# Graph attention on one core: prologue order, pieces of x, and the closing quarters rearranged

**Trace summary.** One profiled execution on the slowest core, in us unless ns is written; L12 is line 12 of the kernel. 1 busy time (PEld: TensorE's weight loads), 2 busy tenths in 40 slices (PEclk: granted clock), 3 DMA queues, 4 the chain that ended last, 5 costly groups with the idle time before them and its releaser, 6 DMA issues.

```text
span 206.9 us, 5892 instructions
## 1 busy us (share of the span) xinstructions
PE 195.0 (94%) x2251; PEld 179.0 (86%) x2251; DVE 191.8 (93%) x301; ACT 169.5 (82%) x273; POOL 18.7 (9%) x42
## 2 busy tenths in 40 slices
PE   6879899999999799999999999999999999999990
PEld 6769789999889699999999899999998999999980
DVE  1889999999999999999999799999996999999974
ACT  2367979999999889999565899999465999996652
POOL 1585012000000000001000000010000000010033
PEclk9999999999999999999999999999999999999997
DMA  6999977999999999999999999999999999997002
GB/s 149 370 418 418 419 291 253 389 392 399 415 420 412 420 416 422 416 418 416 329 401 419 417 420 420 420 420 373 360 418 419 420 421 420 420 418 195 1 0 103
DMA packets 20642, 74.83 MB, mean 362 GB/s; under 512 B 2436, under 2 KB 2704, under 8 KB 20368
## 3 DMA queue, kind: packets, MB, share of 16 engines
q1 hardware_dynamic: 19440, 69.74, 83.8%
q0 software_dynamic: 752, 4.73, 7.8%
q10 hardware_dynamic: 432, 0.13, 0.3%
HBM read 72.48 MB, written 3.68 MB: 368 GB/s over the span
## 4 chain that ended last, share of the span: by engine, by line
PE 66%; DVE 12%; DMA 9%; ACT 6%; issue 3%; POOL 2%; SPq 0%; DVEq 0%; POOLq 0%
PE ps L434 40%; PE ps L437 21%; DMA ring<-in_adjT 6%; DVE w L808 6%; PE ps L399 3%; ACT junk L557 3%; DMA xs<-in_x 3%; DVE gs L815 2%; POOL w L317 1%; ACT gs L547 1%; PE ps L362 1%; DVE acc L848 1%; ACT w L530 1%; PE ps L436 1%; DVE res L898 1%
## 5 line engine op out<-in xcount | busy, mean ns | idle before, releaser
L434 PE MATMUL ps<-gs,w 128*128 128x258 f16 x1024 | 173.7, 273 | 1.6 <-DVE acc L848 1.1
L437 PE MATMUL ps<-gs,w 128*128 128x129 f16 x1024 | 172.9, 220 | 0.0
L808 DVE SCALAR_TENSOR_TENSOR w<-cp,cqp,ring 128x1024 f32<-128x1024 f32 (+1 forms) x124 | 151.5, 1275 | 0.7 <-PE ps L437 0.5
L557 ACT ACTIVATE junk<-ring 128x2048 bf16<-128x2048 int32 x64 | 121.5, 1899 | 11.3 <-issue 10.0
L434 PEld LDWEIGHTS ps<-gs,w 128*128 128x128 f16 x1024 | 99.9, 98 | 15.7 <-DVE w L808 1.3
L437 PEld LDWEIGHTS ps<-gs,w 128*128 128x128 f16 x1024 | 100.0, 98 | 0.5
L332 POOL DMA_DIRECT2D out<-en x3 | 2.6, 879 | 147.4 <-DVEq L866 147.4
L557 ACT ACTIVATION_READ_ACCUMULATOR junk<-ring (+1 forms) x64 | 12.0, 187 | 0.0
L701 DVE BATCH_NORM_STATS2 bst<-xs 128x6 f32<-128x128 f32 x32 | 6.9, 277 | 4.7 <-DMA xs<-in_x 4.7
L547 ACT ACTIVATE gs<-hs,vf 128x129 f16<-128x129 f32 x32 | 11.2, 392 | 0.0
L815 DVE SCALAR_TENSOR_TENSOR gs<-hs,vf,gs 128x129 f16<-128x129 f32 x32 | 10.9, 344 | 0.0
(11 more groups left out here) (81 smaller groups left out, 73.3 us busy)
## 6 DMA issues: line engine op xcount, KB each, us to landing
ring<-in_adjT SPq DMA_DIRECT2D x128, 512.0 KB, 14.8
xs<-in_x SPq DMA_DIRECT2D x3, 512.0 KB, 6.4
cp<-c_scratch POOLq DMA_DIRECT2D x1, 1536.0 KB, 9.4
out<-in_x POOLq DMA_DIRECT2D x1, 1536.0 KB, 14.5
out<-en POOLq DMA_DIRECT2D x3, 512.0 KB, 8.5
xs<-in_x SPq DMA_DIRECT2D x2, 256.0 KB, 3.8
out<-res SPq DMA_DIRECT2D x2, 256.0 KB, 2.0
wT_sb<-in_wT ACTq DMA_DIRECT2D x1, 64.0 KB, 4.5
```

Of the source, the lines that this page charges most:

```text
L434: nc.tensor.matmul(ps[:, i, 0:2 * D], hi, gs[:, jb, :], start=(jb == 0), stop=False)
L437: last = nc.tensor.matmul(ps[:, i, 0:D], lo, gs[:, jb, 0:D], start=False, stop=(jb == T - 1))
L557: nc.scalar.activation(junk[:, pair % 2, :, :], ring[:, k:k + 2, :], ACT.Square, bias=-0.5, accum_out=bits[:, bass.ds(s * (T // 2) + pair, ...
L808: nc.vector.scalar_tensor_tensor(w[:, jb % WR, :], cp[:, bass.ds(s * SC, SC)], cqp[:, jb, 1:2], ring[:, jb % R, :], ALU.max, ALU.mult).the ...
```

**Old kernel.**

| what | value |
|---|---|
| median of 3 runs | 208.42 us (208.12 to 208.54) |
| profiled execution | 208.61 us, span 206.9 us |
| busy TensorE, VectorE, ScalarE, GpSimd | 195.0, 191.8, 169.5, 18.7 us |
| 0 to 25 us: busy TensorE, VectorE, ScalarE | 20.23, 19.14, 14.47 us |
| 201 to 207 us: busy VectorE, ScalarE, GpSimd | 2.94, 1.66, 1.78 us |
| granted TensorE clock | 0.993 |
| adjacency blocks, 512 KB each | 128 |

**Task.**

```python
def reference(x, adj, W, a):                 # x: 4096 x 128, adj: 4096 x 4096 of 0 and 1
    n = jnp.maximum(_layernorm(x, axis=-1), 0.0)
    h = n @ W
    s1, s2 = h @ a[:128, 0], h @ a[128:, 0]
    e = jax.nn.leaky_relu(s1[:, None] + s2[None, :], negative_slope=0.2)
    attention = jax.nn.softmax(jnp.where(adj > 0, e, -9e15), axis=1)
    return x + jax.nn.elu(attention @ h)
```

**Change tried.** The list of loads of x is in tiles now, not in groups, with 2, 2, 4, 4, 4, 8 and 8 tiles for 4, 4, 8, 8 and 8. The units of the deviations end with one unit for groups 6 and 7. VectorE normalises no tile of groups 4 and 5, and GpSimd all four. ScalarE rectifies group 2 before it evacuates h of group 1, and group 3 before the deviations of unit 4. TensorE makes the factor row (`c_wide`) behind the fifth turn instead of ahead of it, and the turn of the minimum (`low`) behind the sixth turn. The sum over `ysum` moves from VectorE to ScalarE. In the last super tile alone, the quarters span 6 column tiles instead of 4. In the closing quarters GpSimd has no part: VectorE adds the residual in the scaling and takes the maximum in an operation of its own; the fourth quarter has no copy on ScalarE, and VectorE reduces both halves straight from PSUM. The second store is cut in two.

```diff
     G = T // GT
-    CHUNK = (1, 1, 2, 2, 2)
+    CHUNK = (2, 2, 4, 4, 4, 8, 8)
     C = len(CHUNK)
-    UNITS = ((0, 1), (1, 2), (2, 4), (4, 6), (6, 7), (7, 8))
+    UNITS = ((0, 1), (1, 2), (2, 4), (4, 6), (6, 8))
     ST = 8
...
     GB0 = 4
-    LOW_AT = 3
+    LOW_AT = 4
     LAST = 4
     LAST0 = 1
+    LAST_END = 6
     WARM = 30
...
         gen_out = sem("gen_out")
-        DVE_TILES = [1, 1, 1, 1, 1, 1, 1, 3]
+        DVE_TILES = [1, 1, 1, 1, 0, 0, 1, 3]
         RUN_GROUPS = 3
...
             for c in range(C):
-                b = slice(at * GT, (at + CHUNK[c]) * GT)
+                b = slice(at, at + CHUNK[c])
                 sp.dma_start(xs[:, b, :], x_v[:, b, :]).then_inc(x_in[c], 16)
...
                 sp.dma_start(ring[:, n % R, :], adjT[n]).then_inc(adj_in[n % R], 16)
-            for half in range(2):
-
-                sp.wait_ge(last_res, 2 * half + 2)
-                t = (S - 1) * ST + half * HB
-                sp.dma_start(out_v[:, t:t + HB, :], res[:, half * HB:(half + 1) * HB, :]).then_inc(last_out, 16)
+            for a, b in ((0, HB), (HB, HB + QB), (HB + QB, ST)):
+
+                sp.wait_ge(last_res, b // QB)
+                t = (S - 1) * ST
+                sp.dma_start(out_v[:, t + a:t + b, :], res[:, a:b, :]).then_inc(last_out, 16)
             general = chosen(sp)
-            sp.wait_ge(last_out, 32)
+            sp.wait_ge(last_out, 48)
             with sp.If(general == 1):
...
                 pool.wait_ge(out_done, s * 16 + 16)
-            pool.wait_ge(xm_ready, 1)
-            for k in range(4):
-
-                b = slice(k * QB, (k + 1) * QB)
-                pool.wait_ge(last_relu, k + 1)
-                nc.gpsimd.tensor_tensor(res[:, b, :], res[:, b, :], xm[:, b, :], ALU.add).then_inc(relu_x, 1)
             general = chosen(pool)
             with pool.If(general == 1):
-                pool.wait_ge(last_out, 32)
+                pool.wait_ge(last_out, 48)
                 with pool.Fori(0, T) as t:
...
                 pe.wait_ge(xn_pool, g + 1)
-                pe.wait_ge(xn_dve, g + 1)
+                pe.wait_ge(xn_dve, len([k for k in range(g + 1) if DVE_TILES[k]]))
                 if g >= 2:
...
                     turn(g + 1)
+                if g == 3:
+
+                    pe.wait_ge(cq_ready, 1)
+                    c_wide(0)
+                    c_wide(1)
+                if g == LOW_AT:
+
+                    pe.wait_ge(low_ready, 1)
+                    pe.wait_ge(c_dve, 1)
+                    nc.tensor.transpose(ps[:, 7, 0:P], low[:, :].to_broadcast([P, P]), ident[:, :]).then_inc(low_turned, 1)
                 pe.wait_ge(yT_ready, g + 1)
...
                     keep_warm(WARM_TURN[2])
-                if g == 2:
-
-                    pe.wait_ge(cq_ready, 1)
-                    c_wide(0)
-                    c_wide(1)
-                if g == LOW_AT:
-
-                    pe.wait_ge(low_ready, 1)
-                    pe.wait_ge(c_dve, 1)
-                    nc.tensor.transpose(ps[:, 7, 0:P], low[:, :].to_broadcast([P, P]),
-                                        ident[:, :]).then_inc(low_turned, 1)
             def products(s, first, jb, banks, ends=False):
...
                     last.then_inc(w_used, 1)
-            def quarters(s, first):
+            def quarters(s, first, n):
                 for quarter in range(4):
-                    for jb in range(T - (LAST0 if first else LAST), T):
+                    for jb in range(T - n, T):
                         products(s, first, jb, range(quarter * QB, (quarter + 1) * QB), quarter == 3)
...
                         products(0, True, jb + k, range(half * HB, (half + 1) * HB), half == 1)
-            quarters(0, True)
-            with pe.Fori(1, S) as s:
-                for jb in range(0, T - LAST, GB):
+            quarters(0, True, LAST0)
+
+            def super_tile(s, n):
+
+                for jb in range(0, T - n, GB):
                     for half in range(2):
...
                             products(s, False, jb + k, range(half * HB, (half + 1) * HB), half == 1)
-                quarters(s, False)
+                quarters(s, False, n)
+
+            with pe.Fori(1, S - 1) as s:
+                super_tile(s, LAST)
+            super_tile(S - 1, LAST_END)
             pe.wait_ge(viol_ready, 1)
...
             deviations(3)
+            rectify(2)
             read_h(1)
...
             factors(slice(0, ST))
-            rectify(2)
+            rectify(3)
             deviations(4)
-            rectify(3)
             read_h(2)
-            deviations(5)
             rectify(4)
...
             g_high(3)
+
+            act.wait_ge(yT_ready, G)
+            nc.scalar.activation(ysum_in[:, :], ysum[:, 0:G], ACT.Identity, accum_out=ysum[:, G:G + 1]).then_inc(ysum_sum, 1)
             read_h(7)
+            act.wait_ge(ysum_sum, 1)
+            nc.scalar.copy(square[:, :], ysum[:, G:G + 1].to_broadcast([P, P])).then_inc(ysum_ready, 1)
             act.wait_ge(h_act, G)
...
             for k in range(4 + 1):
-                if k < 4:
+                if k < 3:
                     b = slice(k * QB, (k + 1) * QB)
...
             def moments(g):
-                if g in first_of:
-
-                    dve.wait_ge(x_in[first_of.index(g)], 16)
                 for t in range(g * GT, (g + 1) * GT):
+                    if t in first_of:
+
+                        dve.wait_ge(x_in[first_of.index(t)], 16)
                     nc.vector.bn_stats(bst[:, t, :], xs[:, t, :]).then_inc(stats_step, 1)
...
             def normalise(g):
+                if not DVE_TILES[g]:
+                    return
                 dve.wait_ge(rstd_ready, unit_of(g) + 1)
...
             normalise(4)
+            moments(7)
             aggregate(4)
+            normalise(5)
             split(1, slice(0, ST))
-            moments(7)
             shifts(4)
-            normalise(5)
-            aggregate(5)
             normalise(6)
-            shifts(5)
             dve.wait_ge(h_act, RUN_GROUPS)
...
             g_low(2)
-
-            dve.wait_ge(yT_ready, G)
-            step(nc.vector.reduce_sum(ysum[:, G:G + 1], ysum[:, 0:G], AX.X))
-            nc.vector.tensor_copy(square[:, :], ysum[:, G:G + 1].to_broadcast([P, P])).then_inc(ysum_ready, 1)
             g_low(3)
...
                     b = slice(k * QB, (k + 1) * QB)
-                    dve.wait_ge(hi_copied, (S - 1) * 2 + k + 1)
-                    nc.vector.tensor_tensor(acc[:, b, :], acc[:, b, :], ps[:, b, D:2 * D],
-                                            ALU.add).then_inc(acc_ready, 1)
+                    if k < 3:
+                        dve.wait_ge(hi_copied, (S - 1) * 2 + k + 1)
+                        nc.vector.tensor_tensor(acc[:, b, :], acc[:, b, :], ps[:, b, D:2 * D],
+                                                ALU.add).then_inc(acc_ready, 1)
+                    else:
+                        dve.wait_ge(acc_done, S * 4)
+                        nc.vector.tensor_reduce(acc[:, b, :], ps[:, b, 0:2 * D].rearrange("p b (h d) -> p b d h", h=2),
+                                                AX.X, ALU.add).then_inc(acc_ready, 1)
                     dve.wait_ge(acc_ready, (S - 1) * 2 + k + 1)
...
                     dve.wait_ge(rt_ready, (S - 1) + k + 1)
-
                     if k == 0:
-                        dve.wait_ge(out_done, 16 * (S - 1))
+                        dve.wait_ge(xm_ready, 1)
                     for i in range(k * QB, (k + 1) * QB):
-                        last = nc.vector.tensor_scalar(res[:, i, :], acc[:, i, 0:F], rt[:, i:i + 1], 0.0,
-                                                       ALU.mult, ALU.max)
-                    last.then_inc(last_relu, 1)
+                        last = nc.vector.scalar_tensor_tensor(res[:, i, :], acc[:, i, 0:F], rt[:, i:i + 1], xm[:, i, :],
+                                                              ALU.mult, ALU.add)
+                    last.then_inc(last_sum, 1)
+                    dve.wait_ge(last_sum, k + 1)
+                    nc.vector.tensor_tensor(res[:, b, :], res[:, b, :], xm[:, b, :], ALU.max).then_inc(last_relu, 1)
                 if k >= 1:
...
                     dve.wait_ge(exp_ready, S - 1 + k)
-                    dve.wait_ge(relu_x, k)
+                    dve.wait_ge(last_relu, k)
                     nc.vector.scalar_tensor_tensor(res[:, b, :], en[:, b, :], 1.0, res[:, b, :], ALU.min,
```

More of the change, by code:

```diff
@@ L107, in gat_kernel @@
         ysum = sb("ysum", [P, G + 1])
+        ysum_in = sb("ysum_in", [P, G])
         square = sb("square", [P, P])
@@ L183, in gat_kernel @@
         h_act = sem("h_act")
+        ysum_sum = sem("ysum_sum")
         ysum_ready = sem("ysum_ready")
@@ L224, in gat_kernel @@
         xm_ready = sem("xm_ready")
+        last_sum = sem("last_sum")
         last_relu = sem("last_relu")
-        relu_x = sem("relu_x")
         last_res = sem("last_res")
@@ L915, in _ @@
                 dve.wait_ge(acc_done, S * 4)
```

(2 more changed lines are left out.)

**Effect.** Change in run time: +1.5%.

| | median | runs | ratio to before, 95% interval |
|---|---|---|---|
| before, same chip | 208.48 us | 208.12 to 208.75 | |
| changed | 211.73 us | 210.30 to 212.95 | 1.015 (1.0104 to 1.0196) |

The change makes the kernel 3.2 us slower. The profiled execution of the changed kernel took 210.54 us, with a span of 208.9 us (208.61 and 206.9 us before). It is on the fast side of the changed kernel's runs, so its trace shows about 2 of the 3.2 us.

A forecast was written before the change was run, and what follows sets the result against it. The prediction took VectorE's chain, tied to TensorE by a boundary wait, as the bound. An earlier last result (0.15 us) plus a smaller last store (0.2 us) gave 0.35 us, to about 208.0 us, range 207.3 to 208.7 us.

The forecast's parts named there:

- The time follows VectorE's chain: Whole kernel: the wait at the first super-tile boundary ties TensorE to VectorE, so VectorE's chain sets the time.
- with almost no idle time: VectorE from its weights at 19.84 us to its last row of checks at 196.65 us, claimed nearly never idle.
- The prologue: Start of kernel: third h product about 0.6 us earlier, first weights 0.35 us earlier, VectorE leading by about 0.65 us.
- the smaller pieces of x: Prologue loads: they let the second and third groups of moments start up to 0.25 us earlier.
- The end on VectorE: Closing quarters: 8.2 us of VectorE work from 196.0 us, last result at 204.25 us instead of 204.40 us.
- the dropped copy and the dropped 0.68 us wait for GpSimd: Closing quarters: savings from removing ScalarE's copy and GpSimd's wait, claimed to be spent again on VectorE.
- The store: Very end: the last store is half as large, claimed to give 0.2 us.
- The warning: Prologue gives nothing as GpSimd's two extra tiles delay turns, longer VectorE tail stands: 208.9 us; chance of slower 0.13.

**Why the prediction was wrong.**

The forecast was 208.0 us, a little faster; measured were 211.7 us, 1.5% slower (1.0104 to 1.0196).

**The main cause.** The change brings in a new tile of 32 bytes per partition, declared in the middle of the list. It pushes the adjacency ring from an address that is a multiple of 256 bytes to one that is 32 past it. The DMA stream of 64 MiB into the ring then runs at 409 GB/s and not 419 (one 512 KB block every 1.280 us and not every 1.248 us), and the last block lands at 194.43 us and not at 192.03 us. With that tile declared last and every instruction of the change kept, the kernel took 208.76 us (ratio to before 1.0004, 0.9994 to 1.0015) and the stream ran at 419 GB/s. The late stream alone costs little: in the kernel before, with the ring moved by 32 bytes (and the tiles behind it by 64), the time was 209.08 us where before took 208.69 us (ratio 1.0021). The 64 bytes are not it: with the tiles behind the ring moved by 64 bytes and the ring left where it was, one execution took 208.56 us and the stream ran at 420 GB/s. And the changed kernel with the old end put back took 208.21 us at 409 GB/s, as long as before (ratio 0.998 to 1.002). The second half of the cause is the new end. Its chain on VectorE starts right behind the kernel's own checks. They wait for ScalarE, which can test the last pair of blocks only when it has landed. The chain takes 8.3 us without a gap, so a delay of the checks goes into the time whole: in the changed kernel they began at 196.77 us and the last result stood at 206.25 us; with the tile last, 194.91 and 204.24 us, 1.86 and 2.01 us earlier.

**"The time follows VectorE's chain": this step failed.** The prediction held two engines against each other and left the adjacency stream out. The row of the page before that should have raised the question is this one, the busy tenths of the DMA engines in 40 slices, 90% or more in nearly every slice up to 186 us:

```profile
DMA  6999977999999999999999999999999999997002
```

In the kernel before, the last block landed at 192.03 us, ScalarE had tested it and was through at 194.34 us, and VectorE's checks started at 195.49 us: a margin of 1.15 us. The new prologue brings VectorE forward and takes 0.6 us of that: with the tile last, ScalarE was through at 194.43 us and the checks started at 194.91 us, a margin of 0.48 us. The late stream costs 2.3 us there (the test of the last pair started at 194.44 us instead of 192.13 us), and the checks started 1.86 us later. So in the changed kernel VectorE's start of the end followed the stream, and the 0.6 us that the prologue had gained were spent waiting. Nor did the prediction ask what the new tile moves. It took the one-line declaration for free.

**VectorE "with almost no idle time": misread.** In the kernel before it waited 3.8 us in all, in two waits of up to 2.0 us, for ScalarE's copies behind TensorE at the second and third boundary between super tiles. There the chain goes through TensorE. This did not decide the outcome, since both engines started earlier.

**The prologue: right but for the pieces of x.** The third h product was to start about 0.6 us earlier and did by 0.59 us; the first weights 0.35 us earlier and did by 0.43 us (by 0.25 us with the tile last). With the tile last VectorE's checks began at 194.91 us and not 195.49 us, a lead of 0.58 us where 0.65 us was forecast. One piece of it was wrong: the smaller pieces of x brought only the first group forward (moments from 3.26 us and not 4.12 us), while the second group's began at 6.13 us and not 5.66 us, and the third's at 7.53 us and not 7.46 us, so the 0.25 us expected there didn't come. With the old pieces of x in the changed kernel the first weights started at 19.45 us and not 19.41 us, so the smaller pieces brought nothing that shows.

**The end on VectorE: right in its terms, given that start.** The chain was forecast to start at 196.0 us and to have the last result at 204.25 us. With the tile last it started at 195.98 us and ended at 204.24 us, and its four quarters took 1.64, 1.97, 1.98 and 2.67 us for a forecast of 1.63, 1.97, 1.97 and 2.65 us. In the changed kernel it started at 197.97 us. The conclusion that the dropped copy and the dropped 0.68 us wait for GpSimd are spent again on VectorE stands.

**The store: not seen.** A last store of half the size was to give 0.2 us. With the tile last, the last result came 0.16 us earlier than before, and the span was 206.9 us in both, so from the last result to the end it took 2.7 us and not 2.5 us. That is one execution of each kernel. Without the stream's loss the change came out at 208.76 us, level with before: the forecast gain of 0.35 us would be a ratio of 0.9983, outside the measured 0.9994 to 1.0015.

**The warning: wrong mechanism.** The stated way to a slower kernel was that GpSimd's two extra tiles hold up the turns (208.9 us). They did not: TensorE waited 1.5 us for GpSimd's tiles, 1.1 us before, all of it ahead of the fourth turn and so before the fifth and sixth groups, which have the extra tiles. The first product of the attention started at 24.34 us and not at 25.15 us.

**Open.** The profiled execution of the changed kernel took 210.54 us and the median is 211.73 us, so another 1.2 us is in no trace that was taken. With the tile last the median is 208.76 us, so the placement of the tile costs that part as well; by what path stays open. The old end put back whole does not say whether the quarters of six tiles or VectorE's added work take the slack. The aligned ring stood at a multiple of 512 bytes as well, so 256 was not told from 512. With the ring 64 and 128 bytes past such a multiple, tiles ahead of it had moved too, and no kernel moved those alone. The new prologue with the old end and an aligned ring was not run.

**What to carry to other kernels.**

Before a tile is added in the middle of a list of SBUF tiles, look at where it pushes the destination of the largest DMA stream; declare small new tiles last, or pad. A resource that is busy over 90% for the whole span belongs in the sum even if no wait names it: find when its last piece lands, which engine takes it up first, and what margin is left. An end in which every step runs without a gap on one engine has no slack, and hands any delay ahead of it to the total.

**What was not expected of the hardware.**

A 4096-byte row per partition, written by DMA into SBUF, went at 419 to 420 GB/s with the destination at a multiple of 256 bytes and at 409 GB/s with it 32, 64 or 128 bytes past one. All three offsets cost alike (one block every 1.280 us against 1.248 us), and the tiles behind the ring cost nothing off such a multiple (420 GB/s with `w` and `junk` at 64 past one, in a single execution). The Trainium skill, page "DMA: Bandwidth & Descriptors", section "How a descriptor splits into AXI transactions", says that a transaction can read less than 256 bytes but has to start at a 256-byte boundary. As an estimate by that rule, if a write goes by it as a read does, a 4096-byte row off the boundary takes 17 transactions instead of 16 whatever the offset, 6% more. The traces agree in that all three offsets are slow and equal; the loss that they show is 2.5%, and no run here counts transactions.
